# Graph attention on one core: first maxima in two halves, second scores between the weight's transposes, unused message rows filled earlier, one square root per group

## What was changed

In the first block the maxima of heads 0 to 3 are finished, turned and stored while those of heads 4 to 7 are still being found, and the rows of the first two heads are loaded into buffers of their own as soon as the projection is done. In the second block half of the 24 score products are put between the transposes of W2, all ten second maxima come behind the splitting of W2, the second rows move to ScalarE's DMA queue, and SyncE's filling loop starts as soon as the relation tables are stored. In the third block each group's tiles are measured first, one square root then covers the group, and the normalised rows follow in later units.

```diff
-        SLOTS = 5
+        SLOTS, AT_MAXIMA = 5, 6
         with ExitStack() as st:
             sb = holder(st)
             HA = NT * HEADS * HCOLS
             rows_v = region_h[:, HA:HA + 2 * NP].rearrange("p (u s) -> p u s", u=2)
-            rows_m = region_p[:, UPPER:UPPER + 2 * NP].rearrange("p (u s) -> p u s", u=2)
+            rows_a, rows_b = (region_p[:, UPPER + 2 * c * NP:UPPER + 2 * (c + 1) * NP].rearrange("p (u s) -> p u s", u=2)
+                              for c in range(2))
             tt = region_x[:, 0:SLOTS * NP].rearrange("p (u s) -> p u s", u=SLOTS)
...
-            m_sb = sb("m_sb", [80, 2, P])
...
+            hn = [part.rearrange("p (j c) -> p j c", c=HEAD_DIM) for part in (
+                region_p[:, UPPER + 4 * NP:UPPER + 5 * NP], region_h[:, HA:HA + NP])]
             b1c = sb("b1c", [P, KH])
...
                     with nc.allow_non_contiguous_dma(reason="bias as columns"):
                         sp.dma_start(b1c[:, :], b1.rearrange("(k p) -> p k", p=P)).then_inc(s_b1, 16)
+                    mr = m_rows.rearrange("(c h j) p -> h c (j p)", c=2, j=NT)
+                    halves = m_rows.rearrange("(c f r) p -> f r c p", c=2, f=2)
+
+                    def store_maxima(f):
+                        sp.wait_ge(s_rows, f + 1)
+                        sp.dma_start(halves[f:f + 1].rearrange("o r c p -> (o r) c p"), m_sb[:, f, :, :]).then_inc(s_moved, 16)
+                        all_moved(sp, 1)
+
+                    def load(h):
+                        g = h % 2
+                        sp.dma_start(rows_a[:, g, :], mr[h:h + 1, 0, :].to_broadcast([P, NP])).then_inc(s_vm[g], 16)
+                        sp.dma_start(rows_b[:, g, :], mr[h:h + 1, 1, :].to_broadcast([P, NP])).then_inc(s_vm[g], 16)
+
                     for h in range(HEADS):
                         if h >= 2:
                             sp.wait_ge(s_rowf, h - 1)
                         sp.dma_start(rows_v[:, h % 2, :], row_of(uv_rows, 2 * h)).then_inc(s_row[h % 2], 16)
-                    sp.wait_ge(s_rows, 1)
-                    sp.dma_start(m_rows.rearrange("(c r) p -> r c p", c=2), m_sb[:, :, :]).then_inc(s_moved, 16)
-                    all_moved(sp, 1)
-                    mr = m_rows.rearrange("(c h j) p -> h c (j p)", c=2, j=NT)
-                    for h in range(HEADS):
-                        g = h % 2
-                        if h >= 2:
-                            sp.wait_ge(s_sub, (h - 1) * NT)
-                        sp.dma_start(rows_v[:, g, :], mr[h:h + 1, 0, :].to_broadcast([P, NP])).then_inc(s_vm[g], 16)
-                        sp.dma_start(rows_m[:, g, :], mr[h:h + 1, 1, :].to_broadcast([P, NP])).then_inc(s_vm[g], 16)
+                        if h == HALF + 1:
+                            store_maxima(0)
+                    sp.wait_ge(s_val, NT)
+                    load(0)
+                    load(1)
+                    store_maxima(1)
+                    for h in range(2, HEADS):
+                        sp.wait_ge(s_sub, (h - 1) * NT)
+                        load(h)
 
...
-                    act.wait_ge(s_turned, 1)
-                    nc.scalar.copy(m_sb[:, :, :].rearrange("p c n -> p (c n)"), banks(0, 2 * P)[:80, :]).then_inc(s_rows, 1)
+                        if j in (AT_MAXIMA, NT - 1):
+                            f = j // (NT - 1)
+                            act.wait_ge(s_turned, f + 1)
+                            nc.scalar.copy(m_sb[:, f, :, :].rearrange("p c n -> p (c n)"),
+                                           banks(4, 2 * P)[:HALF * NT, :]).then_inc(s_rows, 1)
...
                     link = chain(dve)
                     v.memset(hA[:, :, :, HEAD_DIM:], 1.0)
+                    uvc = uv[:, :, :].rearrange("p (h c) j -> p h c j", c=2)
+                    v.tensor_scalar(u_pos[:, :, :], uvc[:, :, 0, :], 1.0 - NEG_SLOPE, None, ALU.mult)
+                    v.tensor_scalar(u_neg[:, :, :], uvc[:, :, 0, :], NEG_SLOPE, None, ALU.mult)
+
+                    def maxima(f):
+                        hs = slice(f * HALF, (f + 1) * HALF)
+                        m, mz, vd = M[:, hs, :], Mz[:, hs, :], uvc[:, hs, 1, :]
+                        dve.wait_ge(s_rowf, HALF * (f + 1))
+                        link(v.scalar_tensor_tensor(m, m, NEGATIVE / 2, m, ALU.is_gt, ALU.mult))
+                        link(v.tensor_tensor(m, m, vd, ALU.add))
+                        link(v.tensor_scalar(mz, m, NEG_SLOPE, None, ALU.mult))
+                        link(v.tensor_tensor(mz, mz, m, ALU.max))
+                        v.tensor_tensor(shifted[:, 0, hs, :], vd, mz, ALU.subtract)
+                        v.scalar_tensor_tensor(shifted[:, 1, hs, :], vd, NEG_SLOPE, mz, ALU.mult, ALU.subtract).then_inc(s_M, 1)
+
                     for h in range(HEADS):
                         dve.wait_ge(s_row[h % 2], 16 * (h // 2 + 1))
                         for j in range(NT):
                             link(v.tensor_tensor_reduce(out=unused[:, :], in0=mask[:, j, :], in1=rows_v[:, h % 2, :], scale=1.0,
                                                         scalar=NEGATIVE, op0=ALU.add, op1=ALU.max, accum_out=M[:, h, j:j + 1]))
                         dve.sem_inc(s_rowf, 1)
-                    dve.wait_ge(s_rowf, HEADS)
-                    uvc = uv[:, :, :].rearrange("p (h c) j -> p h c j", c=2)
-
-                    v.tensor_scalar(u_pos[:, :, :], uvc[:, :, 0, :], 1.0 - NEG_SLOPE, None, ALU.mult)
-                    v.tensor_scalar(u_neg[:, :, :], uvc[:, :, 0, :], NEG_SLOPE, None, ALU.mult)
-
-                    link(v.scalar_tensor_tensor(M[:, :, :], M[:, :, :], NEGATIVE / 2, M[:, :, :], ALU.is_gt, ALU.mult))
-                    link(v.tensor_tensor(M[:, :, :], M[:, :, :], uvc[:, :, 1, :], ALU.add))
-                    link(v.tensor_scalar(Mz[:, :, :], M[:, :, :], NEG_SLOPE, None, ALU.mult))
-                    link(v.tensor_tensor(Mz[:, :, :], Mz[:, :, :], M[:, :, :], ALU.max))
-                    v.tensor_tensor(shifted[:, 0, :, :], uvc[:, :, 1, :], Mz[:, :, :], ALU.subtract)
-                    v.scalar_tensor_tensor(shifted[:, 1, :, :], uvc[:, :, 1, :], NEG_SLOPE, Mz[:, :, :],
-                                           ALU.mult, ALU.subtract).then_inc(s_M, 1)
+                        if h % HALF == HALF - 1:
+                            maxima(h // HALF)
                     hd = HEAD_DIM
...
                                                         w1T[:, k, at:at + 512], start=(k == 0), stop=(k == KD - 1))
                         last.then_inc(s_val, 1)
+                        if j in (AT_MAXIMA, NT - 1):
+                            f = j // (NT - 1)
+                            pe.wait_ge(s_M, f + 1)
+                            if f:
+                                pe.wait_ge(s_rows, 1)
+                            for c in range(2):
+                                last = nc.tensor.transpose(banks(4, 2 * P)[:HALF * NT, c * P:(c + 1) * P],
+                                                           shifted[:, c, f * HALF:(f + 1) * HALF, :].rearrange("p h j -> p (h j)"),
+                                                           ident[:, :])
+                            last.then_inc(s_turned, 1)
                     pe.wait_ge(s_valt, NT)
-                    pe.wait_ge(s_M, 1)
-                    for c in range(2):
-                        last = nc.tensor.transpose(banks(0, 2 * P)[:80, c * P:(c + 1) * P],
-                                                   shifted[:, c, :, :].rearrange("p h j -> p (h j)"), ident[:, :])
-                    last.then_inc(s_turned, 1)
...
                     sp.dma_start(slot_table.rearrange("(j p r) o -> p j (r o)", p=P, r=RELATIONS),
                                  pairi[:, 0, :, :]).then_inc(s_slots, 16)
-                    sp.wait_ge(s_rows, 2)
-                    sp.dma_start(m2_rows, rows2).then_inc(s_moved, 16)
-                    all_moved(sp, 1)
-                    for c, row in enumerate((row_a, row_b)):
-                        sp.dma_start(row, row_of(m2_rows, c)).then_inc(s_rm, 16)
...
                         nc.scalar.copy(h1hi[j % 2][:, :, :], hA[:, j, :, 0:HEAD_DIM]).then_inc(s_h1h, 1)
 
-                    act.wait_ge(s_uv2d, 1)
-                    nc.scalar.copy(uvT2, banks(5, NP)[:2, :]).then_inc(s_uv2r, 1)
-                    act.wait_ge(s_uv2t, 1)
-                    nc.scalar.copy(uv2[:, :, :], PS[:, 4, 2 * P:2 * P + 2 * NT].rearrange("p (j c) -> p c j", c=2)).then_inc(s_uv2, 1)
                     for k in range(KH):
+                        if k == KH - 1:
+                            act.wait_ge(s_uv2d, 1)
+                            nc.scalar.copy(uvT2, banks(5, NP)[:2, :]).then_inc(s_uv2r, 1)
                         act.wait_ge(s_w2t, k + 1)
                         nc.scalar.copy(w2hi[:, k, :], banks(2 * (k % 2), DIM)).then_inc(s_w2h, 1)
                     high(0)
+                    act.wait_ge(s_uv2t, 1)
```

(127 more changed lines are left out.)

## What the kernel has to compute

```python
def gat_layer(x, W, att_src, att_dst, bias, src, dst, heads, out_ch, concat):
    n = x.shape[0]
    h = (x @ W.T).reshape(n, heads, out_ch)
    a_src = jnp.einsum('nhc,hc->nh', h, att_src)
    a_dst = jnp.einsum('nhc,hc->nh', h, att_dst)
    e = jax.nn.leaky_relu(a_src[src] + a_dst[dst], NEG_SLOPE)
    m = jax.ops.segment_max(e, dst, num_segments=n)
    ex = jnp.exp(e - m[dst])
    denom = jax.ops.segment_sum(ex, dst, num_segments=n)
    alpha = ex / (denom[dst] + EPS)
    out = jax.ops.segment_sum(alpha[:, :, None] * h[src], dst, num_segments=n)
    ...
def _graph_encoder(x, edge_index, edge_type, W_rel, W_root, b_rgcn, W_gcn, b_gcn):
    ...
    h1 = jnp.einsum('rni,rio->no', mean, W_rel) + x @ W_root + b_rgcn
    xw = h1 @ W_gcn
    ...
h = jnp.maximum(_layernorm(x), 0.0)
x = x + _L0_gnn_ref(h, ...)      # gat_layer (8 heads of 128), relu, gat_layer (1 head of 768)
h = jnp.maximum(_layernorm(x), 0.0)
x = x + _L1_gnn_ref(h, ...)      # the graph encoder
```

## Where the time went without the edit

| what | before |
|---|---|
| median of 3 runs | 2500.75 us (2499.61 to 2506.84) |
| the profiled execution, its own time | 2485.78 us |
| its span in the profile | 2484.0 us |
| TensorE busy (matmul) | 2253.1 us, 91% |
| VectorE busy | 1446.1 us, 58% |
| ScalarE busy | 716.6 us, 29% |
| GpSimd busy | 692.7 us, 28% |
| mean granted TensorE clock | 0.959 of full |
| DMA traffic | 344.87 MB, mean 139 GB/s |

### One profiled run, no edit

The page is one execution under the profiler, slowest core; times in us unless marked ns, Lnnn a source line. Parts: engine busy times, 40 slices in busy tenths (PEclk is TensorE's granted clock), DMA queues, the critical chain, the costliest instruction groups (busy, mean ns, idle before and its releaser), DMA issues. The chain is left out here.

```text
span 2484.0 us, 45947 instructions
## 1 busy us (share of the span) xinstructions
PE 2253.1 (91%) x14395; PEld 1831.3 (74%) x14440; DVE 1446.1 (58%) x2089; ACT 716.6 (29%) x1011; POOL 692.7 (28%) x686
## 2 busy tenths in 40 slices
PE   7989898488888778599999999999999998999999
PEld 4666643488857666488888888888888884555878
DVE  8789979899958566434444444444444433433322
ACT  4257620355521136312223222322232210000210
POOL 0000000000027367214444444442111116775000
PEclk9999999799989889799999999999999998999999
DMA  4000011111020761426655665566555639887022
GB/s 168 1 2 0 3 44 41 65 43 43 22 54 23 284 234 39 145 92 202 222 190 184 202 222 190 185 200 222 190 186 205 215 101 340 296 302 247 1 74 74
DMA packets 129469, 344.87 MB, mean 139 GB/s; under 512 B 26579, under 2 KB 46078, under 8 KB 129268
## 3 DMA queue, kind: packets, MB, share of 16 engines
q1 hardware_dynamic: 72644, 163.17, 19.0%
q0 software_dynamic: 37168, 127.24, 15.7%
q10 hardware_dynamic: 19584, 53.49, 5.6%
HBM read 254.27 MB, written 89.56 MB: 138 GB/s over the span
## 5 line engine op out<-in xcount | busy, mean ns | idle before, releaser
L1657 PE MATMUL PS<-whi,ghi 128*128 (+1 forms) x1752 | 460.1, 343 | 0.0
L1657 PE MATMUL PS<-wlo,ghi 128*128 (+1 forms) x1752 | 448.4, 337 | 0.0
L1657 PE MATMUL PS<-whi,glo 128*128 (+1 forms) x1752 | 447.9, 336 | 0.0
L178 POOL DMA_INDIRECT slot_of<-slot_table,slot_at x176 | 188.5, 1071 | 816.5 <-DMA slot_table<-region_x 717.7
L1541 ACT CAST ghi<-PS 128x768 fp32r<-128x768 f32 x147 | 117.8, 801 | 736.6 <-issue 351.2
L1506 POOL DMA_INDIRECT region_h<-h_dram,rtab x137 | 150.3, 1097 | 567.8 <-PE PS L1643 552.2
L1657 PEld LDWEIGHTS PS<-whi,glo 128*128 128x128 f32 x1752 | 268.4, 188 | 36.6
L1657 PEld LDWEIGHTS PS<-wlo,ghi 128*128 128x128 f32 x1752 | 268.4, 189 | 35.9
L1657 PEld LDWEIGHTS PS<-whi,ghi 128*128 128x128 f32 x1752 | 268.1, 189 | 29.7
L1587 DVE TENSOR_TENSOR glo<-PS,ghi 128x768 fp32r<-128x768 f32 x147 | 140.8, 958 | 248.7 <-ACT ghi L1541 248.7
L1600 DVE COPY region_h<-PS 128x768 f32<-128x768 f32 x136 | 130.0, 956 | 235.6 <-PE PS L1657 232.2
(11 more groups left out here) (306 smaller groups left out, 3120.8 us busy)
## 6 DMA issues: line engine op xcount, KB each, us to landing
wraw<-in_L_gnn_W_rel_dram SPq DMA_DIRECT2D x34, 2304.0 KB, 12.9
msg_dram<-region_h ACTq DMA_DIRECT2D x136, 384.0 KB, 2.4
msg_dram<-CT SPq DMA_DIRECT2D x54, 384.0 KB, 3.7
region_p<-m_rows SPq DMA_DIRECT2D x10, 640.0 KB, 5.2
ct_dram<-CT SPq DMA_DIRECT2D x1, 6400.0 KB, 29.0
region_h<-ct_dram SPq DMA_DIRECT2D x10, 640.0 KB, 4.7
region_p<-in_L_gnn_W_dram SPq DMA_DIRECT2D x2, 3072.0 KB, 12.0
region_h<-uv_rows SPq DMA_DIRECT2D x8, 640.0 KB, 3.8
```

The costliest lines, as they stand in the source:

```text
L178: pool.indirect_dma_start(result[:, t:t + 1], None, table, bass.IndirectOffsetOnAxis(index[:, t:t + 1], 0)).then_inc(done[c % 2], 16)
L1657: last = nc.tensor.matmul(banks(2 + 2 * u, DIM)[:, a:a + w], g[:, u, k, :], w_[:, slot, k, a:a + w].rearrange("p o n -> p (o n)"), start=( ...
```

## Expected

The prediction took waits, not an engine's work, to bound the kernel where the change acts. Its terms, -22, -8, -2.5, -4 and -1, summed to -37.5 us, all on the path, giving 2463 us, range 2454 to 2473.

## Timing with the edit

New time over old: 0.9887, so faster.

| what | before | after |
|---|---|---|
| median (4 runs each) | 2500.18 us (2492.75 to 2506.84) | 2471.57 us (2460.17 to 2473.80) |
| ratio | | 0.9887, 95% interval 0.9852 to 0.9923 |
| profiled execution, its span | 2485.78 us, 2484.0 us | 2472.44 us, 2470.3 us |
| TensorE, VectorE, ScalarE, GpSimd busy | 2253.1, 1446.1, 716.6, 692.7 us | 2264.0, 1445.3, 701.9, 691.8 us |

The account below looks back on a forecast made before the run.

Parts of the forecast that it names:

- the term for the fills: End of second block: with the loop started at the tables, VectorE's 23.7 us idle falls to about 1.4, -22 us.
- The first maxima: First block: VectorE's 9.2 us wait for the first head's rows goes, a second short chain costs about 1, -8 us.
- The second scores and maxima: Second block: products start some 12 us earlier, but the second tile waits for maxima ending 2 to 3 earlier, -2.5 us.
- The grouped root: Third block: most table loads of 1.28 us go, but measuring holds VectorE and three tiles share a late root, -4 us.
- The restart of TensorE in the third block: Third block's start: TensorE enters after a short idle instead of 29 us, its slow first products shrink, -1 us.
- The strongest danger named: Second block: fills stretch GpSimd's remaining 45 gathers to 4 us each, block closes near 947, time about 2557 us; slower 0.02.

## Review

### Why the prediction was right on the whole and wrong in three terms

The prediction was a gain of 37.5 us, to 2463 us within 2454 to 2473; the kernel came to 2471.6 us, 28.6 us faster by the medians, and 23.7 us faster in the three blocks that the change touches. That the median lies inside the range is in part luck: the blocks' 23.7 us alone would have given about 2476.5, outside it. The other 4.9 us have no part of the change behind them that these traces show, and runs of one kernel differ by more than that (2492.75 to 2506.84 us before). The three blocks are, in order: the first layer's maxima and projection; W2 with the second maxima, the relations' tables and the zero fills; the second attention with its layer norm.

- **Main cause of the gain: the filling loop.** Right in kind. Before, VectorE stood idle for 23.7 us at the end of the second block because the loop in which SyncE writes zeros to unused message rows issued its 54 stores until 876.7 us; with the loop started as soon as the relation tables are stored they end at 814.5, and the idle time is 0.75 us. With this part alone put into the kernel before, the second block fell from 172.0 to 157.5 us and the time from 2502.1 to 2487.6 us.
- **Where 10 us of that went: the term for the fills was mis-sized.** The prediction (-22) let the fills run beside the second product, the one with W2, for nothing. They are not free there: for each tile of nodes VectorE reads four base columns into registers, and such a load takes 0.30 us without fills and 0.91 us (median) beside them. Four of them keep VectorE for some 2.5 us more from its one-hots, the tables that TensorE's next small products read, so its tile takes 12.4 us where TensorE's takes 9.9. TensorE waits, twice about 3 us, and then runs for a while at a granted clock of 0.50, the lower of its two levels (1.2 GHz). From the second tile's cast to VectorE's last row the block took 94.3 us before and 104.3 after. With 20 of the 34 loads moved ahead of the fills it takes 94.4 us again and the third block opens 9.6 us earlier. The Trainium skill, "Runtime: NRT & Kernel Launch", section "Instruction fetch mechanics", puts a TENSOR_LOAD at about 200 ns for each register. The trace shows 0.30 us for one without fills, and the measurement decides. The page "SBUF — State Buffer" of the Trainium skill, section "SBUF: two separate sides", says that DMA transfers and compute operations cannot slow each other. VectorE's one-hots agree, four in 5.70 us with and without fills; the register loads went from 0.30 to 0.91 us all the same.
- **The first maxima.** Said: the 9.2 us wait for the first head's rows goes, a second short chain costs 1, so -8. Right: the wait is gone, the first head starts 8.7 us earlier in its block, and the first block is 9.8 us shorter; the last 1.1 us were not traced to a cause.
- **The second scores and maxima.** Said: TensorE starts earlier by some 12 us but the second tile still waits for the maxima, so -2.5. Right in kind: the second tile's cast comes 53.2 us after the block's start before and 48.9 after, -4.4. TensorE starts 13.7 us earlier (32.4 instead of 46.1 us into the block) and waits 8.7 us before the second tile. On the block this part is worth 2.8 us: it takes 157.5 us with the early fills alone and 154.6 with the whole change. So the second block's -17.3 is -4.4 here, +10.0 between cast and last row, and -22.9 of idle time at its end.
- **The grouped root: off the path.** Said: -4. One square root for a group of tiles does shorten the work, by 2.7 us with the gathers as they are and 3.6 us where 16 of them are moved into the second block, but the third block is ended by GpSimd's 96 gathers, and undoing the root in the changed kernel left the block at 145.4 us against 145.5. With 16 gathers fewer the block took 137.1 us. The prediction named GpSimd's gathers only in the second block and took engines' busy rows for the end of the third. In the trace of before the last gather's row ended 10.7 us ahead of the next block and ScalarE's last row 4.2, so that trace alone hid it; in the kernel after the two distances are 10.9 and 11.2. The Trainium skill, "ScalarE activation tables: per-element evaluation and per-set limits", section "What a function is on this engine", gives 1283 ns for a table load, and the trace agrees with 1.28 us; the price of one was right, only its place was not.
- **The restart of TensorE in the third block.** Said: -1, since it idles briefly instead of 29 us. Wrong: after 6.4 us of idle time its first products run slow for 3.85 us, after 29.3 us for 3.95.
- **The third block grew by 3.5 us**, which nothing in the prediction allowed for. GpSimd's first three gathers take 7.8 us instead of 4.0, and as the gathers set the end, the block is longer by about that. It is so in every kernel here that has the early fills and 96 gathers in this block, with grouped and separate roots alike (145.4 to 145.6 us). Why these three are slow was not tried and stays open.
- **The strongest danger named, the fills stretching GpSimd's gathers in the second block, did not come:** the 80 gathers took 107 us beside the early fills and 111 us before.

### What to carry to other kernels

Bulk transfers moved out of a dead time land beside something: look there not only at the engines' operations but at the small reads of control values, which have no busy rows and here took three times as long beside the fills; issue them before the bulk starts. Before a saving inside a block is counted, ask which engine's last work ends the block, and do not take the end of a gather's row for the end of its work: here the next block began 10.7 to 11.3 us later in all five traces where 96 gathers closed the third block. And look at what a barrier waits for: here the 23.7 us behind SyncE's filling loop were the largest wait on the path that the change removed.

### What the hardware showed that was not expected

A register load on VectorE went from 0.30 to 0.91 us (median, up to 1.45) while 54 stores of 384 KB kept the 16 DMA engines full, with no change in the duration of VectorE's data operations (four one-hots in 5.70 us in both stretches). In the kernel before, four such loads beside the same stores took only 0.44 to 0.59 us, so full DMA engines alone do not set the size; what else does is open.

TensorE's pairs of products went from 0.51 to 0.84 us for 4.6 us after a wait of 3.21 us in the middle of a long busy stretch, and for 3.7 us after one of 2.66, at a granted clock of 0.50, the lower of the two levels (1.2 GHz). The length of the wait alone does not tell when this happens: a wait of 1.94 us in the kernel before and one of 1.73 us in the kernel with 96 early gathers left the pairs at about 0.51, but one of 1.51 us in the kernel with the early fills alone was followed by pairs of 0.84.

And GpSimd's gathers kept their block open 10.7 to 11.3 us past the end of the last gather's row in the five traces where 96 gathers ended the third block, and 9.1 us in the two where 96 gathers stood in the second block, whose code does not wait for the last of them.
